# Last stage by pairs of strips: groups of two strips, units and groups alternating from unit 10

## What was changed

A group holds 2 strips in place of 4, so there are 96 groups, in four passes (pairs of strips) of 24. Units and groups alternate from unit 10 on, one unit for every three groups. The tensor x1 lies in memory by pairs, and the output lies there by groups, so that a group's load and its store are each one contiguous block; the edge rows go to an output tensor of their own, and the host puts the rows in place. The rings of buffers hold more, smaller groups. Two edge taps run after each of 8 groups in place of one after each of 16.

```diff
-HS = NS // 2
-NGH = 2 * NG
+PAIRS = 4
+HS = NS // PAIRS
+NGH = PAIRS * NG
+UNITS_IN_PAIR = NU // PAIRS
+XG_RING, XH_RING, Y_RING = 4, 3, 6
...
-HEAD = NU // 2 + 4
-UNITS_BY = NG - 5
+HEAD = UNITS_IN_PAIR + 2
+GROUPS_PER_UNIT = NG // UNITS_IN_PAIR
...
     for g in range(NGH):
         events.append(("group", g))
-        while u < NU and (u - HEAD) * UNITS_BY < (g + 1) * (NU - HEAD):
+        if u < NU and g % GROUPS_PER_UNIT == 0:
             events.append(("unit", u))
             u += 1
...
-EDGE_LOAD, EDGE_CENTRE, EDGE_FIRST, EDGE_TAPS = NG + 1, NG + 3, NG + 7, NG + 8
-EDGE_EARLY = NG - 4
+LAST_PAIR = (PAIRS - 1) * NG
+EDGE_LOAD, EDGE_CENTRE, EDGE_FIRST, EDGE_TAPS = LAST_PAIR + 1, LAST_PAIR + 5, LAST_PAIR + 9, LAST_PAIR + 11
...
-    x1_dram = nc.dram_tensor("x1", [C, SR, NS, W], f32, kind="Internal").ap()
+    x1_dram = nc.dram_tensor("x1", [PAIRS, C, SR, HS, W], f32, kind="Internal").ap()
...
-        def store_group(eng, g, part):
+        def store_group(eng, g):
 
             eng.wait_ge(y_kept, (g + 1) * (HS // 2))
-            first = g // NG * HS * SR
-            for c in range(part * CG // 2, (part + 1) * CG // 2):
-                eng.dma_start(out[0, g % NG * CG + c, first:first + HS * SR, :].rearrange("(s r) w -> r s w", r=SR),
-                              ys[g % 3][c * SR:(c + 1) * SR, :].rearrange("p (s w) -> p s w", w=W)).then_inc(
-                                  y_stored[part][g % 3], 16)
+            eng.dma_start(out[g // NG, g % NG, :, :], ys[g % Y_RING][:, :]).then_inc(y_stored[g % Y_RING], 16)
...
                 if g % NG == 0:
-                    units_stored(sp, (g // NG + 1) * NU // 2)
-                if g >= 3:
-                    sp.wait_ge(xh_ready, g - 2)
-                    sp.wait_ge(xl_ready, g - 2)
-                c, s = g % NG * CG, g // NG * HS
-                sp.dma_start(xg[g % 3][:, :, :].rearrange("p s w -> p (s w)"),
-                             x1_dram[c:c + CG, :, s:s + HS, :].rearrange("c r s w -> (c r) (s w)")).then_inc(
-                                 xg_loaded[g % 3], 16)
+                    units_stored(sp, (g // NG + 1) * UNITS_IN_PAIR)
+                if g >= XG_RING:
+                    sp.wait_ge(xh_ready, g - XG_RING + 1)
+                    sp.wait_ge(xl_ready, g - XG_RING + 1)
+                c = g % NG * CG
+                sp.dma_start(xg[g % XG_RING][:, :, :].rearrange("p s w -> p (s w)"),
+                             x1_dram[g // NG, c:c + CG, :, :, :].rearrange("c r s w -> (c r) (s w)")).then_inc(
+                                 xg_loaded[g % XG_RING], 16)
...
             sp.wait_ge(ye_tap, 2 * (TAPS - 1))
-            for first, last in ((0, EDGE_EARLY), (EDGE_EARLY, NG)):
-                for i in range(3):
-                    for stored in y_stored:
-                        sp.wait_ge(stored[i], len(range(i, NG + last, 3)) * CG // 2 * 16)
-                channels = slice(first * CG, last * CG)
-                for j in range(2):
-                    sp.dma_start(out[0, channels, SR - 1 + j:SR - 1 + j + (EDGE - 1) * SR + 1:SR, :],
-                                 ye[channels, j * EDGE:(j + 1) * EDGE, :]).then_inc(ye_stored, 16)
-            sp.wait_ge(ye_stored, 64)
+            sp.dma_start(out_edge, ye[:, :, :]).then_inc(ye_stored, 16)
+            sp.wait_ge(ye_stored, 16)
+            for i, stored in enumerate(y_stored):
+                sp.wait_ge(stored, len(range(i, NGH, Y_RING)) * 16)
...
-                    store_group(pool, n, 0)
+                elif n % 2 == 0:
+                    store_group(pool, n)
...
                 if n + 1 < NGH:
                     low_halves(n + 1)
-                if 0 <= n - EDGE_TAPS < 2 * (TAPS - 1):
-                    edge_tap(n - EDGE_TAPS)
+                if 0 <= n - EDGE_TAPS < TAPS - 1:
+                    for j in range(2):
+                        edge_tap(2 * (n - EDGE_TAPS) + j)
```

More of the change, by code:

```diff
@@ L163, in tail_events @@
     return events
-PE_STATS = {1: "v_quad", 2: "x1_sums", 4: "means1", 6: "hidden", 7: "dynamic", 9: "spread"}
-DVE_STATS = {0: "v_dots", 2: "v_quad", 3: "x1_sums", 5: "scale", 8: "dynamic", 10: "spread",
-             11: "bands0", 12: "bands1", 13: "bands2"}
-EDGE_LOAD, EDGE_CENTRE, EDGE_FIRST, EDGE_TAPS = NG + 1, NG + 3, NG + 7, NG + 8
-EDGE_EARLY = NG - 4
+PE_STATS = {1: "v_quad", 2: "x1_sums", 3: "means1", 4: "hidden", 5: "dynamic", 6: "spread"}
+DVE_STATS = {0: "v_dots", 1: "v_quad", 2: "x1_sums", 3: "scale", 5: "dynamic", 6: "spread",
+             7: "bands0", 8: "bands1", 9: "bands2"}
+LAST_PAIR = (PAIRS - 1) * NG
+EDGE_LOAD, EDGE_CENTRE, EDGE_FIRST, EDGE_TAPS = LAST_PAIR + 1, LAST_PAIR + 5, LAST_PAIR + 9, LAST_PAIR + 11
+EDGE_STRIPS = [[((0, 0), 4), ((1, 0), 3)]] * 2 + [[((1, 0), 4), ((0, 1), 3)]] * 2
 TAP_LAGS = [(LAGS.index((dx, dy)), (1 - dy) * 3 + 1 - dx) for dx, dy in ((0, 0), (0, 1), (1, -1), (1, 0), (1, 1))]
@@ L248, in at, with build @@
     return steps.index(name) + 1
-def build(nc, x, x_tiles, qkv_wT, dw_t, lag_t, dw_rep, dw_v, proj_wT, w1T, bn, w2T, b2, bias, const, out):
+def build(nc, x, x_tiles, qkv_wT, dw_t, lag_t, dw_rep, dw_v, proj_wT, w1T, bn, w2T, b2, bias, const, out, out_edge):
     f32 = mybir.dt.float32
@@ L378, in build @@
         conv_stage = ExitStack()
-        xg = [sb(f"x1_group_{n}", [128, HS, W], stack=conv_stage) for n in "abc"]
-        xh = [sb(f"x1_hi_{n}", [128, HS, WB], f32r, conv_stage) for n in "ab"]
-        xl = [sb(f"x1_lo_{n}", [128, HS, WB], f32r, conv_stage) for n in "ab"]
+        xg = [sb(f"x1_group_{n}", [128, HS, W], stack=conv_stage) for n in range(XG_RING)]
+        xh = [sb(f"x1_hi_{n}", [128, HS, WB], f32r, conv_stage) for n in range(XH_RING)]
+        xl = [sb(f"x1_lo_{n}", [128, HS, WB], f32r, conv_stage) for n in range(XH_RING)]
         bands = sb("bands", [128, NG, 3, SR], stack=conv_stage)
-        band_hi = [sb(f"band_hi_{n}", [128, 3, 128], f32r, conv_stage) for n in "ab"]
-        band_lo = [sb(f"band_lo_{n}", [128, 3, 128], f32r, conv_stage) for n in "ab"]
+        band_hi = [sb(f"band_hi_{n}", [128, 3, 128], f32r, conv_stage) for n in range(XH_RING)]
+        band_lo = [sb(f"band_lo_{n}", [128, 3, 128], f32r, conv_stage) for n in range(XH_RING)]
         part_stage = ExitStack()
@@ L387, in build @@
         part_stage.close()
-        ys = [sb(f"y_{n}", [128, HS * W], stack=conv_stage) for n in "abc"]
+        ys = [sb(f"y_{n}", [128, HS * W], stack=conv_stage) for n in range(Y_RING)]
         conv_stage.close()
@@ L428, in build @@
         conv_pads = sem("conv_pads")
-        xg_loaded = [sem(f"xg_loaded_{n}") for n in "abc"]
+        xg_loaded = [sem(f"xg_loaded_{n}") for n in range(XG_RING)]
         xe_loaded, xe_centred = [sem(f"xe_loaded_{n}") for n in range(4)], sem("xe_centred")
@@ L433, in build @@
         y_made, y_kept = sem("y_made"), sem("y_kept")
-        y_stored = [[sem(f"y_stored_{who}_{n}") for n in "abc"] for who in ("pool", "sp")]
+        y_stored = [sem(f"y_stored_{n}") for n in range(Y_RING)]
         ye_begun, ye_tap, ye_stored = sem("ye_begun"), sem("ye_tap"), sem("ye_stored")
@@ L519, in load_group @@
                 if g % NG == 0:
-                    units_stored(sp, (g // NG + 1) * NU // 2)
-                if g >= 3:
-                    sp.wait_ge(xh_ready, g - 2)
-                    sp.wait_ge(xl_ready, g - 2)
-                c, s = g % NG * CG, g // NG * HS
-                sp.dma_start(xg[g % 3][:, :, :].rearrange("p s w -> p (s w)"),
-                             x1_dram[c:c + CG, :, s:s + HS, :].rearrange("c r s w -> (c r) (s w)")).then_inc(
-                                 xg_loaded[g % 3], 16)
+                    units_stored(sp, (g // NG + 1) * UNITS_IN_PAIR)
[6 more added lines that the diff above has]
+                                 xg_loaded[g % XG_RING], 16)
                 if 0 <= g - EDGE_LOAD < 4:
                     j = g - EDGE_LOAD
-                    r, s = ((SR - 2, 0), (SR - 1, 0), (0, 1), (1, 1))[j]
-                    sp.dma_start(xe[:, j * EDGE:(j + 1) * EDGE, 1:1 + W], x1_dram[:, r, s:s + EDGE, :]).then_inc(
-                        xe_loaded[j], 16)
+                    r = (SR - 2, SR - 1, 0, 1)[j]
+                    for k, ((s, first), n) in enumerate(EDGE_STRIPS[j]):
+                        rows = xe[:, j * EDGE + k:j * EDGE + k + 2 * n - 1:2, 1:1 + W]
+                        sp.dma_start(rows, x1_dram[first:first + n, :, r, s, :].rearrange("p c w -> c p w")).then_inc(
+                            xe_loaded[j], 16)
             for u in range(HEAD):
@@ L537, in _ @@
             for n in range(LOOK):
-                if n < 3:
+                if n < XG_RING:
                     load_group(n)
@@ L544, in _ @@
                 elif kind == "group":
-                    if n + 3 < NGH:
-                        load_group(n + 3)
-                    store_group(sp, n, 1)
+                    if n + XG_RING < NGH:
+                        load_group(n + XG_RING)
+                    if n % 2 == 1:
```

(76 more changed lines are left out.)

## The program it belongs to

```python
x = x + _L0_conv_ref(_gn(x), ...)   # qkv 1x1 conv, 3x3 depthwise, channel attention, projection
x = x + _L1_conv_ref(_gn(x), ...)   # 3x3 depthwise with weights made from the pooled, normalised image

def _dynamic_weight(x, w1, gamma, beta, running_mean, running_var, w2, b2):
    pooled = jnp.mean(x, axis=(2, 3))
    h1 = pooled @ w1.T
    h1 = (h1 - running_mean) * jax.lax.rsqrt(running_var + BN_EPS) * gamma + beta
    h1 = jax.nn.sigmoid(h1)
    wdyn = h1 @ w2.T + b2
    return wdyn.reshape(x.shape[0], DIM, K, K)
```

## Baseline

| of the kernel before | |
|---|---|
| time, median of 3 runs | 1390.13 us (1386.89 to 1469.82) |
| time of the profiled execution | 1377.57 us |
| span of its slowest core | 1375.8 us (cores: 1344.3 to 1375.8 us) |
| busy share of the span, PE / DVE / ACT / POOL | 90% / 75% / 43% / 10% |
| DMA | 252.25 MB, 183 GB/s over the span |
| first product of a group on the chain of waits | 1067.84 us |

### One profiled run, no edit

How to read it: one execution, slowest core, us unless ns; L and a number is a source line. 1 busy time by engine, 2 the same in 40 slices (tenths; PEclk the granted TensorE clock), 3 DMA queues, 4 the chain that set the end, 5 groups by cost and what they waited for, 6 DMA issues and landing times.

```text
span 1375.8 us, 12884 instructions; the slowest of 8 cores (1344.3 to 1375.8 us)
## 1 busy us (share of the span) xinstructions
PE 1236.7 (90%) x4891; PEld 902.7 (66%) x4891; DVE 1031.6 (75%) x876; ACT 591.9 (43%) x962; POOL 139.8 (10%) x263
## 2 busy tenths in 40 slices
PE   5998979999999999999999999898567497998896
PEld 4777767777777777777777777673223264665674
DVE  2664757999999999999999999766263243553596
ACT  4342325355455535545554543110000233466974
POOL 2110020000000000000000000001010111221221
PEclk9999989999999999999999999998778798999998
DMA  9999842443443443543544421868999999989786
GB/s 258 244 222 242 202 128 77 121 131 107 130 126 106 136 126 98 143 121 103 143 116 109 115 76 40 252 151 263 289 324 311 316 311 298 274 232 265 215 234 181
DMA packets 66395, 252.25 MB, mean 183 GB/s; under 512 B 9363, under 2 KB 26428, under 8 KB 50772
## 3 DMA queue, kind: packets, MB, share of 16 engines
q1 hardware_dynamic: 43610, 135.10, 35.2%
q0 software_dynamic: 22480, 113.27, 30.8%
q10 hardware_dynamic: 244, 3.06, 0.8%
HBM read 172.60 MB, written 78.79 MB: 183 GB/s over the span
## 4 chain that ended last, share of the span: by engine, by line
DVE 48%; PE 25%; DMA 9%; issue 4%; ACT 1%; SPq 0%; POOL 0%; POOLq 0%; ACTq 0%
DVE v_sum_a L963 22%; DVE v_sum_b L963 20%; PE banks L905 16%; PE banks L860 5%; DVE x_turned L950 5%; DMA x<-v_x 3%; DMA v_x<-v 3%; DMA x_group_b<-x 1%; PE banks L691 1%; DMA v<-v_sum_a 1%; DMA v_sum_b<-in_x 1%; PE banks L780 1%; PE banks L809 1%; PE banks L800 0%; PE banks L761 0%
## 5 line engine op out<-in xcount | busy, mean ns | idle before, releaser
L691 PE MATMUL banks<-x_moving,x_turned 128*128 128x480 f32 x3072 | 764.7, 404 | 25.6 <-DMA constants<-in_const 16.0
L691 PEld LDWEIGHTS banks<-x_moving,x_turned 128*128 128x128 f32 x3072 | 585.0, 191 | 184.8 <-issue 65.3
L963 DVE SCALAR_TENSOR_TENSOR v_sum_a<-v_rows_a,v_dw,v_sum_a 96x2048 f32<-96x2048 f32 (+1 forms) x136 | 304.2, 2237 | 16.8 <-ACT v_sum_a L1299 13.3
L963 DVE SCALAR_TENSOR_TENSOR v_sum_b<-v_rows_b,v_dw,v_sum_b 96x2048 f32<-96x2048 f32 x128 | 300.3, 2346 | 3.2
L860 PE MATMUL banks<-v_in,out_w 96*96 96x512 f32 x216 | 117.1, 694 | 22.3 <-DMA v_in<-v 20.8
L707 PE MATMUL banks<-v_x,w_fold 96*96 96x512 f32 x256 | 131.7, 595 | 2.5 <-ACT v_rows_a L1279 1.4
L1279 ACT ACTIVATE v_rows_b<-banks,v_bias 96x512 f32<-96x512 f32 x64 | 43.8, 684 | 165.7 <-PE banks L707 121.9
L1279 ACT ACTIVATE v_rows_a<-banks,v_bias 96x512 f32<-96x512 f32 x64 | 43.7, 683 | 161.7 <-PE banks L707 125.8
L1117 DVE TENSOR_TENSOR x_in<-banks,x_in 96x1024 f32<-96x1024 f32 x54 | 65.0, 1218 | 54.8 <-PE banks L860 54.8
L950 DVE TENSOR_TENSOR x_turned<-x_turned_raw,x_turned 128x1152 fp32r<-128x1152 f32 x64 | 86.2, 1347 | 17.2 <-ACT x_turned L1242 17.2
L860 PEld LDWEIGHTS banks<-v_in,out_w 96*96 96x96 f32 x216 | 39.5, 189 | 88.8 <-issue 56.6
(11 more groups left out here) (232 smaller groups left out, 1095.8 us busy)
## 6 DMA issues: line engine op xcount, KB each, us to landing
x_turned_raw<-in_x_tiles SPq DMA_DIRECT2D x64, 576.0 KB, 5.9
v_x<-in_x POOLq DMA_DIRECT2D x48, 768.0 KB, 10.2
x_in<-in_x SPq DMA_DIRECT2D x27, 768.0 KB, 17.2
v_in<-v SPq DMA_DIRECT2D x27, 768.0 KB, 21.2
x<-x_in POOLq DMA_DIRECT2D x27, 768.0 KB, 12.5
v<-v_sum_b POOLq DMA_DIRECT2D x16, 768.0 KB, 5.1
v<-v_sum_a POOLq DMA_DIRECT2D x15, 768.0 KB, 5.1
x_group_a<-x SPq DMA_DIRECT2D x16, 512.0 KB, 7.5
```

The source lines that it names most:

```text
L691: ins = nc.tensor.matmul(bank(k)[:, 0:LAGN], xt[:, slot, start:start + 128], xm[:, first:first + 5, p * C:(p + 1) * C], start=(r == 0 and ...
L963: nc.vector.scalar_tensor_tensor(o, vb[u % 2][:, dy:dy + rows, dx:dx + W], v_dw[:, t:t + 1], o, ALU.mult, ALU.add).then_inc(v_tap, 1)
```

## Forecast, written ahead of the run

Full DMA engines bound it while units run, then small operations of ScalarE and VectorE: 1264 us, plus 118 for the remaining groups and 5 for the last store, gave a 1387 us span; time 1396 us, range 1368 to 1418.

## Timing with the edit

Change in run time: +2.2%.

| | kernel before | changed kernel |
|---|---|---|
| time, median | 1389.57 us (4 runs) | 1414.12 us (4 runs) |
| the same, timed again with the experiments | 1374.19 us | 1400.43 us |
| time of the profiled execution | 1377.57 us | 1403.2 us |
| span of its slowest core | 1375.8 us | 1401.4 us |
| last unit's products begin, all cores | 1191 to 1216 us | 1245 to 1262 us |

The changed kernel is slower; whether by more than 2% stays open. The ratio to the kernel before is 1.0215, with a 95% interval of 1.0154 to 1.0276. (The first pair of medians, 24.6 us or 1.018 apart, is of all executions.) When both were timed again it was 1.0215 again, 1.0179 to 1.0251: about 26 us.

The account below looks back on a forecast made before the run.

Parts of the forecast that it names:

- the fixed work: Small operations that don't shrink with a group: ScalarE 2.5 us for each small group, VectorE 1.04 for bands plus about 0.66.
- the direction: Whole kernel: span ends at 1387 us, 11 us later than before; chance of slower by over 2% 0.15.
- The unit stretch: From 945 us to the last unit's end: full DMA engines move 96 MB at 300 GB/s in 319 us, ending at 1264.
- The groups behind the last unit without taps: Small groups after the last unit, before and after the taps: 2.5 us each, ScalarE's work, over TensorE's 2.2.
- The six groups between, with the edge work of ScalarE: Behind the last unit, before the tap groups: 12 us in all for edges on ScalarE, beside 2.5 us a group.
- The eight groups with taps: Behind the last unit: VectorE's bands, x_lo and two edge taps, 5.8 us a group; three buffers hide little of it.
- The end: After the last group: 5 us for the last store, which no edge store follows, where before 11 us follow.
- The strongest way to the other side: Output stores in 2 KB runs let full DMA move 96 MB at 325 GB/s, in 295 us: time 1377 us; faster 0.09.

## Afterwards

### Why the prediction was wrong

The main cause of the slower time is that the work a group needs whatever its size is now done 96 times and not 48, in a chain that TensorE waits for. With three of the four small band copies and three of the four subtractions of each group left out, the changed kernel took 1379.7 us where it took 1400.4 with all of them: 21 of the 26 us by which it was slower, with some 6 us of doubt (1.0063 and 1.0215 times the kernel before). (It was left untested whether the kernel before would gain by the same.) The second part is the edge taps, the rows at the edges of strips that VectorE works out, two taps behind each of eight small groups: with 14 of 16 left out the changed kernel took 1386.7 us, 14 less, while the same edit in the kernel before moved nothing (ratio 1.0000, 0.9981 to 1.0019). The two were not left out together, so their sum isn't known. Against both stands the early start of groups, worth 43 us: with small groups that begin as late as before, the kernel took 1443 to 1445 us.

The prediction named the fixed work and the direction, but forecast 1396 us, 6 over the kernel before, and the measured medians lay 25 apart. Its steps, by the slowest core of each kernel:

- The unit stretch. It said that the last unit would end at 1264 us, 45 later than before, because full transfers at 300 GB/s need that long for 96 MB. It ended at 1265.9, with 94.2 MB moved at a mean of 293 GB/s. The number was right and the mechanism only in part, so it owes something to luck: transfers were full, at 305 GB/s, from 960 to 1200 us, but over the last cycles, with the DMA share down to 0.66, the chain of small operations set the pace, 11.73 us for a unit and three groups. With one of four band copies left the cycle took 10.33, and the last unit came 5 us earlier. Groups began earlier than said, their first products at 994.7 us and not 1005.
- The groups behind the last unit without taps. **This is the step that failed**: "2.5 us, over TensorE's 2.2", ScalarE's work for a group taken as the pace. ScalarE's work is 2.55 us and TensorE's 2.35, but the groups took 3.1. The sum of one engine's work is the pace only if that engine never waits. Here it alternates: begin the next group, then take out the result of this one. The result waits for TensorE, TensorE for VectorE, and VectorE for the begin. With ScalarE begun two groups ahead, groups took 2.37 us with the same instructions for as long as their loads had landed. The 13 groups behind the last unit took 41.9 us and not 32.5, and the five behind the taps 14.9 and not 12.5: 11.8 us too little. The six groups between, with the edge work of ScalarE, took 24.9 us where 27 were forecast.
- The eight groups with taps: 5.8 us each, 46 in all. They took 5.72, 46 in all. That was right, and so was that three buffers hide little of it.
- The end: 5 us for the last store, "which no edge store follows". One does follow: the edge rows go to their own tensor, but SyncE issues that store last, and it lands 7.3 us after its issue.

```profile
1393.72 0.43 SPq L554 DMA_DIRECT2D out_edge<-strip_edge_y  x1
```

From the end of the last y to the end of the span it took 8.1 us (8.8 from its beginning, 11.7 before). The edge rows had been ready since the last tap, at about 1377.5 us, so this store could have been issued ahead of the last groups' stores; no run tries it.
- The sum was then 11 us on the span, where the span grew by 25.6; of the 14.6 us between, 11.8 are the failed step. The time named lay only 6 us above the median before, less than the sum itself gave. That shading toward no change was argued from nothing. The measured 1414 us lies within the range named, but the change is four times the one forecast.

The strongest way to the other side was that stores in runs of 2 KB would lift transfers to 325 GB/s. In the full stretch the packets from 512 B to 2 KB fell from 3840 to none, and the rate stayed at 305. "Perfetto Trace Analysis" of the Trainium skill, section DMA Optimizations, holds that small transfers under 2 KB carry a significant overhead and that larger ones can improve throughput; in this case the measurement shows no gain. It is no clean test of runs, since group loads went from 4 KB to 2 KB for each partition at the same time.

Why halving a group doesn't halve its work is in two durations: ScalarE's x_hi, the high half of a group's input, took 1.16 us for 1024 columns before and 0.72 for 512 now. The line through them has 0.28 us that doesn't shrink and 0.86 ns for each column. "ScalarE: Activation LUTs" of the Trainium skill, in the section What ACT_TABLE_LOAD costs, gives about 280 ns and 0.833 ns for each column for an instruction whose bias is a pointer operand, as that of x_hi is; the trace agrees. The band copies are of 96 columns, 0.28 us each, whatever the size of the group, and there are 384 now where there were 192.

### What to carry to other kernels

Before a tile is made smaller to start a stage earlier, list what a tile costs that doesn't depend on its size, and look for the stretch where no transfer hides it: here the early start gave 43 us and the fixed work took more than that back. When engines hand a tile around, don't take the busiest engine's sum as the pace; write the instructions of the in-order engine down in their order and follow one tile round, for that loop gave 3.1 us where the sum was 2.55. And side work in slots between tiles is free only while it and the tile's own work fit under the leading engine's time for that tile: one tap of 2.07 us behind a tile of 4.4 us cost nothing, two behind a tile of 2.35 us cost about half of the 29 us that 14 taps take by themselves.

### What was not expected of the hardware

The rate of full transfers, from 960 to 1200 us, was 305 GB/s in both kernels, although the packets from 512 B to 2 KB fell from 3840 to none. And the granted clock of the slowest core was 0.76 between 1320 and 1360 us and 0.67 from there to the end, a mean of stretches at 2.4 and at 1.2 GHz, where the kernel before had 0.91 in its last 56 us. What TensorE did before it fell was to wait for VectorE, mostly 1.5 to 3.4 us ahead of each group. While VectorE leads that costs nothing (its pace stayed at 5.72 us), but the lower clock was met once on the chain after the last tap: the products of a group that took 2.35 us elsewhere took 4.19 at 1379.33 us.
